# Layer 0 attention in bands: scores by 32 rows of TensorE, values by 32 columns, one maximum and one subtraction a tile

## What was changed

The four bands of 32 rows of `qT` hold two heads each per half, so the scores become eight matmuls of 154 columns, each with 32 rows, and each band writes a PSUM bank of its own (four banks instead of three). `kblk` shrinks to 154 columns per half. The values become 17 matmuls with 32 stationary columns each, in four lanes by the output's partitions, issued in turns; `vblk` shrinks to 32 columns a block, and is built with ten operations instead of two. The columns of `wv` are permuted while they are loaded. The turned probabilities have two banks instead of three, and the third group of transposes waits until the first has been copied out. The maximum and the subtraction of a tile are one operation each.

```diff
-    blocks = blocks_of(hpg)
+    LANES = P // 32
+    PAIR = 2 * KEYS
+    BANK = ng * PAIR
+    blocks = [(c, q) for c in range(RCH) for q in range(ng * LANES) if c * P < (q + 1) * PAIR and (c + 1) * P > q * PAIR]
+    lanes = [[i for q in range(ng * j, ng * j + ng) for i, (c, qq) in enumerate(blocks) if qq == q] for j in range(LANES)]
+    turns = [i for row in itertools.zip_longest(*lanes) for i in row if i is not None]
     scale = float(dh) ** -0.5
...
-        kmask = m.sb("kmask", [P, hpg])
-        vmask = m.sb("vmask", [P, len(blocks), hpg])
-        kblk = m.sb("kblk", [P, 2, ng, hpg * KEYS])
-        vblk = m.sb("vblk", [P, 2, len(blocks), P])
+        kmask8 = m.sb("kmask8", [P, hpg])
+        kmask = m.sb("kmask", [P, 2])
+        vmask = m.sb("vmask", [P, RCH, HEADS])
+        kblk = m.sb("kblk", [P, 2, ng, PAIR])
+        vblk = m.sb("vblk", [P, 2, len(blocks), 32])
...
-        ps_sc = m.ps("ps_sc", [P, NSB, 512])
+        ps_sc = m.ps("ps_sc", [P, LANES, 512])
         ps_xq = m.ps("ps_xq", [P, 512])
-        ps_p = m.ps("ps_p", [P, 3, 512])
+        ps_p = m.ps("ps_p", [P, 2, 512])
+        scores = ps_sc[:, :, 0:BANK].rearrange("p j (x k) -> p j x k", k=KEYS)
...
+            def turn_p(T, j):
+
+                for c in range(4 * j, min(RCH, 4 * j + 4)):
+                    n = min(P, ROWS - c * P)
+                    mm = pe.transpose(ps_p[0:n, j % 2, c % 4 * P:(c % 4 + 1) * P], z[:, T % NZ, c * P:c * P + n], C.ident[:, :])
+                mm.then_inc(s["turned_p"], 1)
...
-                    for j, (a, _) in enumerate(SB):
-                        wait(pe, s["z_done"], NSB * (T - 1) + j + 1)
-                        for jj, g, h0, h1 in pieces:
-                            if jj == j:
-                                mm = pe.matmul(ps_sc[:, j, (h0 - a) * KEYS:(h1 - a) * KEYS], qT[:, g, :],
-                                               kblk[:, b % 2, g, (h0 - g * hpg) * KEYS:(h1 - g * hpg) * KEYS],
-                                               start=True, stop=True)
-                        mm.then_inc(s["scores_done"], 1)
+                    wait(pe, s["z_done"], T)
+                    for g in range(ng):
+                        for j in range(LANES):
+                            lane = slice(32 * j, 32 * j + 32)
+                            mm = pe.matmul(ps_sc[:, j, g * PAIR:(g + 1) * PAIR], qT[lane, g, :], kblk[lane, b % 2, g, :],
+                                           start=True, stop=True)
+                    mm.then_inc(s["scores_done"], 1)
                 if has(T - 2):
                     pe.wait_ge(s["norm_done"], T - 1)
                     if T == 2:
                         pe.wait_ge(s["kT_done"], 1)
-                    for j in range(3):
-                        wait(pe, s["pT_done"], 3 * (T - 3) + j + 1)
-                        for c in range(4 * j, min(RCH, 4 * j + 4)):
-                            n = min(P, ROWS - c * P)
-                            mm = pe.transpose(ps_p[0:n, j, c % 4 * P:(c % 4 + 1) * P], z[:, (T - 2) % NZ, c * P:c * P + n],
-                                              C.ident[:, :])
-                        mm.then_inc(s["turned_p"], 1)
+                    for j in range(2):
+                        wait(pe, s["pT_done"], 3 * (T - 3) + 3 - j)
+                        turn_p(T - 2, j)
                 if has(T + 1):
                     turn_x(T + 1)
                 if has(T - 2):
+                    pe.wait_ge(s["pT_done"], 3 * (T - 2) + 1)
+                    turn_p(T - 2, 2)
                     wait(pe, s["xo_done"], T - 2)
                     bv = (T - 2) // TPB
                     if t == 2:
                         pe.wait_ge(s["v_done"], bv + 1)
-                    for g in range(ng):
-                        mine = [i for i, (c, gg) in enumerate(blocks) if gg == g]
-                        for i in mine:
-                            c = blocks[i][0]
-                            if g == 0 and (i == mine[0] or c % 4 == 0):
-                                pe.wait_ge(s["pT_done"], 3 * (T - 2) + c // 4 + 1)
-                            if g == 1 and c == 8:
-                                pe.wait_ge(s["pT_done"], 3 * (T - 2) + 3)
-                            n = min(P, ROWS - c * P)
-                            mm = pe.matmul(ps_v[:, g * P:(g + 1) * P], vblk[0:n, bv % 2, i, :], pT[0:n, c, :],
-                                           start=(i == mine[0]), stop=(i == mine[-1]))
+                    ready = 0
+                    for i in turns:
+                        c, q = blocks[i]
+                        j, g = q // ng, q % ng
+                        if c // 4 >= ready:
+                            pe.wait_ge(s["pT_done"], 3 * (T - 2) + c // 4 + 1)
+                            ready = c // 4 + 1
+                        mine = [cc for cc, qq in blocks if qq == q]
+                        n = min(P, ROWS - c * P)
+                        mm = pe.matmul(ps_v[32 * j:32 * j + 32, g * P:(g + 1) * P], vblk[0:n, bv % 2, i, :], pT[0:n, c, :],
+                                       start=(c == mine[0]), stop=(c == mine[-1]))
...
+            for g in range(ng):
+                for k, (at, n) in enumerate(CTX_K):
+                    act.dma_start(wv[0:n, k, :].rearrange("p (j g d) -> p g j d", j=LANES, g=ng)[:, g, :, :],
+                                  w["wv"][at:at + n, g * P:(g + 1) * P].rearrange("p (j d) -> p j d", j=LANES)
+                                  ).then_inc(weights_in, 16)
+                act.dma_start(wv[DC - P:DC - P + 1, 1, :].rearrange("p (j g d) -> p g j d", j=LANES, g=ng)[:, g, :, :],
+                              w["bv"].unsqueeze(0)[:, g * P:(g + 1) * P].rearrange("p (j d) -> p j d", j=LANES)
+                              ).then_inc(weights_in, 16)
             act.dma_start(gbo[:, :], w["bo"].partition_broadcast(P)).then_inc(weights_in, 16)
             def v_copy(pair):
...
-                wait(dve, s["scores_done"], NSB * TPB * (b - 1))
+                wait(dve, s["scores_done"], TPB * (b - 1))
                 if b:
                     dve.wait_ge(s["kT_done"], 1)
                     rows = kT[:, :, b, :]
                 else:
                     dve.wait_ge(s["mask_step"], 5)
+                    dve.tensor_reduce(kmask[:, :], kmask8[:, :].rearrange("p (j i) -> p i j", i=2), AX,
+                                      ALU.add).then_inc(s["kmask_done"], 1)
+                    dve.wait_ge(s["kmask_done"], 1)
                     dve.wait_ge(s["k_proj"], 1)
                     rows = ps_p[:, 0, 0:ng * KEYS].rearrange("p (g k) -> p g k", g=ng)
                 dve.tensor_tensor(kblk[:, b % 2, :, :].rearrange("p g (h k) -> p g h k", k=KEYS),
-                                  rows.unsqueeze(2).broadcast_to((P, ng, hpg, KEYS)),
-                                  kmask[:, :].unsqueeze(1).unsqueeze(3).broadcast_to((P, ng, hpg, KEYS)),
+                                  rows.unsqueeze(2).broadcast_to((P, ng, 2, KEYS)),
+                                  kmask[:, :].unsqueeze(1).unsqueeze(3).broadcast_to((P, ng, 2, KEYS)),
                                   ALU.mult).then_inc(s["k_done"], 1)
 
             def block_values(b):
...
-                for g, mine in vgroups:
-                    i0, n, c0 = mine[0], len(mine), blocks[mine[0]][0]
-                    ins = dve.tensor_tensor(vblk[:, b % 2, i0:i0 + n, :].rearrange("p i (h d) -> p i h d", d=dh),
-                                            v_flat[:, b, c0:c0 + n, :].unsqueeze(2).broadcast_to((P, n, hpg, dh)),
-                                            vmask[:, i0:i0 + n, :].unsqueeze(3).broadcast_to((P, n, hpg, dh)), ALU.mult)
+                    dve.wait_ge(s["mask_step"], 7)
+                for c in range(RCH):
+                    mine = [i for i, (cc, _) in enumerate(blocks) if cc == c]
+                    i0, n, q0 = mine[0], len(mine), blocks[mine[0]][1]
+                    ins = dve.tensor_tensor(vblk[:, b % 2, i0:i0 + n, :].rearrange("p i (h d) -> p (i h) d", d=dh),
+                                            v_flat[:, b, c, :].unsqueeze(1).broadcast_to((P, 2 * n, dh)),
+                                            vmask[:, c, 2 * q0:2 * (q0 + n)].unsqueeze(2).broadcast_to((P, 2 * n, dh)), ALU.mult)
                 ins.then_inc(s["v_done"], 1)
...
-                    for j, (h0, h1) in enumerate(SB):
-                        dve.wait_ge(s["scores_done"], T * NSB + j + 1)
-                        dve.tensor_reduce(mx[:, h0:h1],
-                                          ps_sc[:, j, 0:(h1 - h0) * KEYS].rearrange("p (h k) -> p h k", k=KEYS), AX,
-                                          ALU.max).then_inc(s["max_done"], 1)
+                    dve.wait_ge(s["scores_done"], T + 1)
+                    dve.tensor_reduce(mx[:, :].rearrange("p (j x) -> p j x", j=LANES), scores, AX, ALU.max).then_inc(s["max_done"], 1)
                 if has(T - 1):
                     sums(T - 1, (t - 1) % 2)
                 if has(T):
```

(81 more changed lines are left out.)

## The computation

```python
def _L0_xattn_ref(query, key_value, Wq, bq, Wk, bk, Wv, bv, Wo, bo):
    ...
    q = (query @ Wq + bq).reshape(B, Nq, H, D).transpose(0, 2, 1, 3)
    k = (key_value @ Wk + bk).reshape(B, Nkv, H, D).transpose(0, 2, 1, 3)
    v = (key_value @ Wv + bv).reshape(B, Nkv, H, D).transpose(0, 2, 1, 3)
    attn = jnp.einsum('bhqd,bhkd->bhqk', q, k) * scale
    attn = jnp.clip(attn, -CLAMP, CLAMP)
    attn = jax.nn.softmax(attn, axis=-1)
    ...
    x = jnp.einsum('bhqk,bhkd->bqhd', attn, v).reshape(B, Nq, Cq)
    return x @ Wo + bo
...
x = x + jnp.tanh(g_xattn[0]) * _L0_xattn_ref(_layernorm(x, axis=-1), ctx_768, ...)
```

## The kernel as it stood

| what | us |
|---|---|
| median of 3 runs | 1261.27 |
| the profiled execution's own time | 1260.63 |
| its span | 1258.9 |
| PE busy in the span | 1157.2 (92%) |
| DVE busy | 927.4 (74%) |
| ACT busy | 846.3 (67%) |
| POOL busy | 535.3 (43%) |

### One profiled run, no edit

The page is one execution under the profiler, slowest core; times in us unless marked ns, Lnnn a source line. Parts: engine busy times, 40 slices in busy tenths (PEclk is TensorE's granted clock), DMA queues, the critical chain, the costliest instruction groups (busy, mean ns, idle before and its releaser), DMA issues. The chain is left out here.

```text
span 1258.9 us, 25200 instructions
## 1 busy us (share of the span) xinstructions
PE 1157.2 (92%) x8357; PEld 873.2 (69%) x8357; DVE 927.4 (74%) x2056; ACT 846.3 (67%) x2400; POOL 535.3 (43%) x506
## 2 busy tenths in 40 slices
PE   6899999996885999999999999949999999959798
PEld 4788888874443777777777777726777777735476
DVE  4968888865744566666666668738999999769798
ACT  3677777772673566566666665509888888649897
POOL 3777777752044222122222221028888888500000
PEclk9999999997996999999999999979999999979899
DMA  5323333217954253333333333241525252100134
GB/s 134 90 89 102 101 101 101 92 51 222 278 171 137 63 120 118 120 111 118 109 116 120 113 121 89 64 163 46 152 72 149 68 150 72 55 5 1 34 105 131
DMA packets 128765, 133.89 MB, mean 106 GB/s; under 512 B 23433, under 2 KB 112703, under 8 KB 128511
## 3 DMA queue, kind: packets, MB, share of 16 engines
q1 hardware_dynamic: 120909, 113.09, 29.2%
q0 software_dynamic: 6816, 18.62, 5.5%
q10 hardware_dynamic: 914, 0.59, 0.2%
HBM read 83.70 MB, written 48.55 MB: 105 GB/s over the span
## 5 line engine op out<-in xcount | busy, mean ns | idle before, releaser
L1456 ACT ACTIVATE exp_h<-exp_ps_h,exp_b_now 128x256 f32<-128x256 f32 x312 | 129.1, 464 | 160.8 <-PE exp_ps_h L1394 156.9
L1358 POOL DMA_INDIRECT exp_xg<-xn,all_token_of x78 | 93.7, 1202 | 308.5 <-PE exp_ps_x L1373 293.1
L1394 PE MATMUL exp_ps_h<-exp_xhi,exp_w_now 128*128 128x256 bf16 x1248 | 213.7, 275 | 4.8 <-DVE exp_xlo L1487 4.8
L1840 ACT ACTIVATE a_z<-a_ps_sc,a_nmx 128x77 f32<-128x77 f32 x512 | 159.3, 367 | 33.5 <-DVE a_nmx L1942 33.5
L1394 PE MATMUL exp_ps_h<-exp_xlo,exp_w_now 128*128 128x256 bf16 x624 | 171.5, 275 | 0.0
L1562 DVE TENSOR_TENSOR exp_hlo<-exp_h,exp_hhi 128x512 bf16<-128x512 f32 x156 | 107.0, 692 | 81.9 <-ACT exp_hhi L1460 79.4
L1406 PE MATMUL exp_ps_y<-moe_w2s,exp_hhi 128*128 x624 | 147.4, 379 | 0.0
L1394 PEld LDWEIGHTS exp_ps_h<-exp_xhi,exp_w_now 128*128 128x128 bf16 x1248 | 123.1, 99 | 20.5 <-issue 5.3
L1840 ACT ACTIVATION_READ_ACCUMULATOR a_z<-a_ps_sc,a_nmx 128x1 f32 x512 | 127.5, 249 | 0.0
L1807 PE MATMUL a_ps_o<-a_v_now,a_phi 128*128 128x256 bf16 (+1 forms) x640 | 106.6, 273 | 2.3 <-DVE a_plo L1931 2.3
L1460 ACT ACTIVATE exp_hhi<-exp_h 128x512 bf16<-128x512 f32 x156 | 98.3, 630 | 5.0
(11 more groups left out here) (251 smaller groups left out, 2784.9 us busy)
## 6 DMA issues: line engine op xcount, KB each, us to landing
a_stage<-in_L_ffn_W_dram SPq DMA_DIRECT2D x64, 256.0 KB, 3.2
y_slots<-exp_y SPq DMA_DIRECT2D x78, 128.0 KB, 1.7
fold_k<-route_kst SPq DMA_DIRECT2D x16, 308.0 KB, 4.1
fold_v<-route_vst SPq DMA_DIRECT2D x16, 308.0 KB
exp_job_in<-fold_k SPq DMA_DIRECT2D x14, 352.0 KB, 3.3
exp_job_in<-fold_v SPq DMA_DIRECT2D x14, 352.0 KB, 3.3
a_x<-in_x_dram SPq DMA_DIRECT2D x32, 128.0 KB, 2.2
x<-a_xo SPq DMA_DIRECT2D x32, 128.0 KB, 1.7
```

What stands on the lines that cost most here:

```text
L1358: pool.indirect_dma_start(out=xg[:, v, u, :], out_offset=None, in_=xn_dram[:, :], in_offset=bass.IndirectOffsetOnAxis(ap=at.bitcast(U32), ...
L1394: mm = pe.matmul(ps_h[:, i, f % 2 * SLOT_T:(f % 2 + 1) * SLOT_T], w1_now[:, v, k, hl, f * P:(f + 1) * P], xx[:, k, :], start=(q == 0), sto ...
L1456: ins = act.activation(h[:, f, :], ps_h[:, i, f % 2 * SLOT_T:(f % 2 + 1) * SLOT_T], ACT.Gelu_apprx_tanh, bias=b1_now[:, v, f:f + 1])
L1840: ins = act.activation(z[:, u, h * KEYS:(h + 1) * KEYS], ps_sc[:, j, (h - SB[j][0]) * KEYS:(h - SB[j][0] + 1) * KEYS], ACT.Exp, bias=nmx[: ...
```

## Timing with the edit

Run time went down by 1.7%.

The changed kernel takes 1239.88 us (median of four runs, 1238.44 to 1240.53) against 1261.26 us before: 21.4 us less, a ratio of 0.9826 with a 95% interval of 0.9812 to 0.9841.

The account below looks back on a forecast made before the run. The prediction took two loops to bound the attention tiles, TensorE's own order and ScalarE's from relu to relu, the latter remaining at about 7.3 us a tile. Sum: 1261 - 18 + 2 = 1245 us, range 1229 to 1256.

Parts of the forecast that it names:

- Two loops share the period, TensorE's own order and the one through ScalarE, and the second stays: In layer 0's attention tiles of 7.92 us, ScalarE's loop from relu to relu remains, so the saving isn't kept whole.
- Scores, 2.2 us to 0.6 us: TensorE's scores in one attention tile: four overlapping bands take 0.6 us instead of about 2.2, by analogy with column strips.
- TensorE falls to about 5 us a tile: TensorE, busy 64.00 of 64.00 us in the attention before, needs about 5 us for each tile.
- Values, 2.5 us to 1.2 us: TensorE's values in one tile: 34 instructions instead of 22, at 36 ns each, take 1.2 us instead of 2.5.
- The last copy ends 4.8 us after relu, queries at 5.6, a tile of 7.3 us, 18 us in all: ScalarE's last probability copy, 0.8 us of values, then 1.6 to 1.7: 0.6 us less a tile, some 30 tiles.
- VectorE isn't the limit: In the attention tiles VectorE, busy 55.58 of 64 us before, has four operations fewer and doesn't set the pace.
- The start costs 2 us: At the kernel's start, three more loads of shorter rows cost about 2 us, a guess.
- TensorE's clock could fall with the idle gaps: Gaps over 1.5 us a tile could halve TensorE's clock: nearly 9 us a tile, kernel about 1285; any slower result 0.08.

## Review

### Why the prediction was right, and which of its terms were off

The prediction was 1245 us, between 1229 and 1256, and faster with a chance of 0.88; the kernel took 1239.88 us. The main cause of the 21.4 us: the values, computed in four strips of 32 columns side by side, take 1.39 us of TensorE a tile instead of 2.53, and they lie on the loop that sets the pace of most of the 32 tiles: ScalarE's relu (its first operation of a tile), exponential and copies of the turned probabilities, then TensorE's values and queries, then relu again. With the strips alone undone a usual tile went from 7.01 back to 7.89 us and 25 tiles from 176.1 to 197.2 us, nearly the 198.0 us before the change; the kernel took 1257.06 us. With the bands of the scores alone undone a usual tile took 7.18 us and the kernel 1252.73 us; 25 tiles took 10.0 us more, 4.2 in the usual tile and 5.8 around the tiles in which VectorE also builds key or value blocks. With both undone the kernel took 1263.68 us against 1259.83 for the kernel before measured beside it, so what is left of the change costs a little.

- **Two loops share the period, TensorE's own order and the one through ScalarE, and the second stays.** Right. TensorE went from 64.00 to 52.40 us busy in a stretch of 64, and the tile only from 7.92 to 7.01 us. When one weight copy (0.51 us of ScalarE's order) was moved out of the loop, with no work removed, the tile fell to 6.50 us and the kernel to 1228.7 us.
- **Scores, 2.2 us to 0.6 us.** Nearly right, and taken from column strips by analogy: 0.74 us in bands, 2.21 us for the same instructions without bands. With float32 and 154 columns that is 2.21 / 0.74 = 3.0x. The Trainium skill, "TensorE: Matmul & The Clock Gate", section "Part 3: Packing small matmuls — row/col tiling", gives 3.07x for four row bands of 512 columns. The trace agrees.
- **TensorE falls to about 5 us a tile.** Too low: it was busy 52.40 us of 64, or 5.7 us a tile, in part since the scores and the values shrank less than forecast. It cost nothing, as TensorE waits 1.25 us in every tile.
- **Values, 2.5 us to 1.2 us.** Somewhat too short: they measured 1.39, or 41 ns an instruction instead of 36. The change from and to strips costs time beside it: with wide values these followed the start of the third turn (the last two transposes) after 0.27 us instead of 0.37, and the next relu came 1.61 us after the queries' start instead of 1.71. The weight loads of the queries idle 0.20 us after strips and not at all after wide values; but 0.17 us of such idle time also stood ahead of the values before the change, at full width on both sides, so idle loads alone don't show what a change of width costs. The Trainium skill, "TensorEngine Tiling (Array Packing)", section "Key Properties", says that a change of tiling mode drains the engine; by that rule, the trace agrees.
- **The last copy ends 4.8 us after relu, queries at 5.6, a tile of 7.3 us, 18 us in all.** This is the term that was mis-sized. The last copy ended at 4.45 us (193.30 + 0.26 against relu at 189.11) and the queries started at 5.30 us, 0.85 behind it where 0.8 was forecast; 1.71 us from there to relu is nearly the 1.6 to 1.7 forecast. Two things had been read too long: the first copy starts 2.91 us after relu and no longer 3.04, by our reading because shorter scores let the first transposes end before ScalarE comes for them (with the bands undone it was 3.06 again); and the third turn runs beside the second copy almost wholly. So a tile saves 0.91 us rather than 0.6: 21.9 us over 25 tiles, 2.5 us more in the last tiles.
- **VectorE isn't the limit.** Right in the usual tile: with maximum and subtraction in four parts each the kernel took 1239.68 us. It does become part of the limit in the few tiles in which it builds value blocks (7.38 and 7.42 us instead of 7.01).
- **The start costs 2 us.** Not seen as a loss: the first relu came 0.9 us later (26.73 against 25.84 us), the sixth 0.6 us earlier. Between variants the first relu lay anywhere from 23.65 to 29.62 us, so a few microseconds of the start can't be put down to the loads.
- **TensorE's clock could fall with the idle gaps.** Not in the steady tiles: with 1.25 us of idle time in each the granted clock stayed at 1.00, the 2.4 GHz level, from 96 to 264 us. From 20 to 96 us it was 0.93 against 0.98 before. With the weight copy moved it fell to the 1.2 GHz level twice for 3.4 us among the later tiles.

One thing was not foreseen: 4.2 of the 25.0 us gained by the end of this attention were missing at the end of the kernel, in stages whose code is the same. There TensorE stood at the 1.2 GHz level for 88.8 us against 82.0 before, and where 1.6 of the 4.2 us were lost its granted clock was 0.83 against 0.95. Why the clock stayed low for longer is open.

### What to carry to other kernels

When the fullest engine is relieved, add up the loop that is left, by starts in the timeline, before counting the gain: of 1.47 us saved on the scores, 0.17 reached a usual tile, and of 1.07 us saved on the values (2.46 to 1.39) 0.88 did. Count the unusual tiles too: with the bands undone 25 tiles took 10.0 us more, of which only 4.2 lay in the usual tile. Look for the wait that collects the freed time (here the third turn, 1.25 us a tile) and ask what its releaser does ahead of it that nobody is waiting for; one operation moved was worth 11.2 us, half of the whole change. Matmuls of 32 rows or 32 stationary columns, side by side in bands or strips, went at 3.0 and 2.7 times the pace here (46 and 41 ns an instruction instead of 138 and 112; the values need 34 instead of 22), but about 0.1 us went to each change between strips and full width.

### What the runs showed of the hardware

- Sixteen float32 matmul instructions of 32 rows and 154 columns, four bands in turn into four PSUM banks, take 0.74 us; with 128 rows each they take 2.21 us.
- Thirty-four of 128 rows and 32 stationary columns take 1.39 us, the route stage's sixteen 0.58 us (283.63 to 284.21). Here the loads of weights kept up, 34 in 1.19 us, so strips paid even with a new stationary operand for each matmul.
- One VectorE operation over four PSUM banks of 308 columns takes 1.44 us, four of one bank 1.62 to 1.64 us: only about 0.06 us for each operation saved. The four overlap: each takes 0.47 us, and they start 0.39 us apart.
- Ten small operations that build value blocks (64 or 32 columns each, median 213 ns) were no cheaper in total than two of 640 and 768 columns: 2.56 to 2.60 us in three builds of the changed kernel and 3.55 us in the fourth, against 2.36 to 2.37 us for the two.
